# Scale and epsilon of the query and key norms: from VectorE, behind its sum, to GpSimd, in front of its power

### Which function is being tuned?

```python
# layer 2 (stage l2x)
def _rmsnorm(x, w, eps=1e-06):
    var = jnp.mean(xf * xf, axis=-1, keepdims=True)
    return (xf * jax.lax.rsqrt(var + eps)) * w
q = _rmsnorm(x @ Wq + bq, qn_w); k = _rmsnorm(ctx @ Wk + bk, kn_w)
probs = jax.nn.softmax(q @ k.T * scale + mask)
out = (probs @ v) @ Wo
# layer 3 (stage l3x): self attention and attention to ctx, both _gqa
def _ln(x, w, b):
    mu = jnp.mean(x, axis=-1, keepdims=True)
    var = jnp.mean(jnp.square(x - mu), axis=-1, keepdims=True)
    return (x - mu) * jax.lax.rsqrt(var + 1e-05) * w + b
q = _ln(linear_fp8(ln_out, wq), qln_w, qln_b); k = _ln(...)
core = softmax(q @ k.T * scale) @ v
out = fp8(concat([core, cross]) / smooth) @ wproj.T * scale
x = x + jnp.tanh(g_xattn[3]) * out
```

### What does the change do?

GpSimd reads the raw sums, applies the scale and epsilon in a `tensor_scalar` of its own into the same tile, waits for it by its step semaphore, and then takes the power. VectorE's semaphore for the unit is set by the sum, and its own `tensor_scalar`, with the wait for the sum in front of it, is gone. The arithmetic and the other instructions are as before.

```diff
@@ GpSimd, power(u)
                     pool.wait_ge(s["stat_ready"], r + 1)
                     if r >= 2:
                         pool.wait_ge(s["norm_ready"], r - 1)
+                    st.mark(pool.tensor_scalar(uve[r % 2][:, :], usum[r % 2][:, :], 1.0 / P,
+                                               1e-6 if f.biased else EPS, ALU.mult, ALU.add))
+                    st.wait()
                     pool.tensor_tensor(urs[r % 2][:, :], uve[r % 2][:, :], neg_half[:, 0:4],
                                        ALU.pow).then_inc(s["rs_ready"], 1)
@@ VectorE, mean_square(u)
-                    link(v.tensor_reduce(usum[r % 2][:, :], squared, AX.X, ALU.add))
-                    v.tensor_scalar(uve[r % 2][:, :], usum[r % 2][:, :], 1.0 / P, 1e-6 if f.biased else EPS,
-                                    ALU.mult, ALU.add).then_inc(s["stat_ready"], 1)
+                    v.tensor_reduce(usum[r % 2][:, :], squared, AX.X, ALU.add).then_inc(s["stat_ready"], 1)
```

### Where does the old version spend its time?

One profiled execution on the slowest core, in us unless ns is written; L12 is line 12 of the kernel. 1 busy time (PEld: TensorE's weight loads), 2 busy tenths in 40 slices (PEclk: granted clock), 3 DMA queues, 4 the chain that ended last, 5 costly groups with the idle time before them and its releaser, 6 DMA issues.

```text
span 1329.1 us, 23540 instructions
## 1 busy us (share of the span) xinstructions
PE 1250.3 (94%) x7122; PEld 1047.7 (79%) x7122; DVE 966.7 (73%) x2457; ACT 812.7 (61%) x2055; POOL 671.1 (50%) x720
## 2 busy tenths in 40 slices
PE   6999999999899999999999899999998999999895
PEld 3556888887588888888986678888887888888785
DVE  7997665677686878664765778787778787876744
ACT  6965222233676767665644776776777877785353
POOL 1111555553343435353433576567677766755453
PEclk9999999999999999999999999999999999999898
DMA  6224455452331321328653990002311100042383
GB/s 241 87 96 131 145 171 176 135 155 74 133 109 44 123 75 65 125 76 318 207 179 119 322 321 2 1 1 64 127 39 50 33 33 33 33 149 87 101 313 111
DMA packets 90139, 159.62 MB, mean 120 GB/s; under 512 B 9324, under 2 KB 50953, under 8 KB 89515
## 3 DMA queue, kind: packets, MB, share of 16 engines
q1 hardware_dynamic: 82811, 144.55, 32.9%
q0 software_dynamic: 6640, 12.67, 2.9%
q10 hardware_dynamic: 576, 1.05, 0.2%
HBM read 103.86 MB, written 58.17 MB: 122 GB/s over the span
## 4 chain that ended last, share of the span: by engine, by line
PE 57%; DVE 16%; issue 9%; POOL 6%; DMA 5%; ACT 5%; SPq 1%; ACTq 0%; POOLq 0%; DVEq 0%
PE ps L1657 9%; PE ps L1799 8%; PE ps L1772 7%; PE ps L1750 6%; PE ps L1817 6%; PE ps L1671 4%; PE ps L1782 4%; POOL urs L1186 3%; PE ps L1761 3%; PE ps L1494 3%; PE ps L2037 3%; DVE usum L3359 2%; DMA rows_out<-tile_y,tile_to 2%; DVE uve L3360 1%; ACT probs L2554 1%
## 5 line engine op out<-in xcount | busy, mean ns | idle before, releaser
L1193 POOL TENSOR_TENSOR probs<-probs,prec 128x512 f32<-128x512 f32 x192 | 202.1, 1053 | 274.3 <-DVE prec L3395 274.2
L2554 ACT ACTIVATE probs<-ps,nmax 128x256 f32<-128x256 f32 x384 | 178.9, 472 | 183.1 <-DVE nmax L3388 120.2
L1772 PE MATMUL ps<-k_feat,q_feat 128*128 128x256 f32 x768 | 197.7, 380 | 1.3 <-ACT probs L2554 0.7
L1799 PE MATMUL ps<-probs_t,v_tok 128*128 128x256 f32 x768 | 197.7, 380 | 0.2 <-ACT ob L2573 0.2
L1186 POOL TENSOR_TENSOR urs<-uve,neg_half 128x4 f32<-128x4 f32 x136 | 137.6, 1012 | 42.3 <-DVE uve L3360 31.2
L1772 PEld LDWEIGHTS ps<-k_feat,q_feat 128*128 128x128 f32 x768 | 135.9, 190 | 15.8 <-issue 3.1
L1799 PEld LDWEIGHTS ps<-probs_t,v_tok 128*128 128x128 f32 x768 | 130.9, 190 | 10.4 <-ACT probs_t L2563 0.4
L1782 PE MATMUL ps<-ident,probs 128*128 128x128 f32 x768 | 116.4, 274 | 17.8 <-ACT probs_t L2563 16.1
L1782 PEld LDWEIGHTS ps<-ident,probs 128*128 128x128 f32 x768 | 91.8, 140 | 52.3 <-issue 25.6
L2563 ACT ACTIVATE probs_t<-ps 128x512 f32<-128x512 f32 x192 | 115.6, 602 | 2.1 <-PE ps L1782 2.1
L2453 ACT ACTIVATE gated<-ps 128x512 f32<-128x512 f32 x48 | 28.7, 598 | 137.8 <-PE ps L1657 137.8
(11 more groups left out here) (498 smaller groups left out, 3404.2 us busy)
## 6 DMA issues: line engine op xcount, KB each, us to landing
rows_in<-zero_rows SPq DMA_DIRECT2D x3, 5200.0 KB, 35.9
mid_more_w<-in_l2f_w SPq DMA_DIRECT2D x14, 768.0 KB, 6.8
tile_w<-in_l3f_w SPq DMA_DIRECT2D x21, 385.5 KB, 6.5
mid_rows<-mid_zero SPq DMA_DIRECT2D x6, 1040.0 KB, 5.4
w<-in_l1f_w SPq DMA_DIRECT2D x24, 256.0 KB, 4.9
spread_w<-we_dram SPq DMA_DIRECT2D x16, 384.0 KB, 3.6
mid_w<-in_l2f_w SPq DMA_DIRECT2D x8, 768.0 KB, 7.1
kv_cross<-kv_out SPq DMA_DIRECT2D x20, 256.0 KB, 2.0
```

Source lines behind the costliest of these rows:

```text
L1193: pool.tensor_tensor(p3, p3, spread(prec[g % 3][:, :], [P, TB, S]), ALU.mult)\
L1772: mm = pe.matmul(ps[g % 2][:, j * S:(j + 1) * S], q_feat[:, h, j * P:(j + 1) * P], k_feat[:, kv, :], start=True, stop=True)
L1799: mm = pe.matmul(ps[6][:, 0:S], v_tok[:, tb, kv * P:(kv + 1) * P], probs_t[g % 2][:, tb, :], start=tb == 0, stop=tb == TB - 1)
L2554: ins = act_e.activation(probs[g % 4][:, j, :], ps[g % 2][:, j * S:(j + 1) * S], ACT.Exp, bias=nmax[g % 3][:, j:j + 1], **kw, accum_out=ps ...
```

### How fast was the old version?

| | |
|---|---|
| measured time, median of 3 | 1332.58 us (1331.32 to 1336.85) |
| span of the profiled execution | 1329.1 us |
| busy: TensorE, weight loads, VectorE, ScalarE, GpSimd | 94%, 79%, 73%, 61%, 50% |
| chain that ended last: TensorE, VectorE, issue, GpSimd | 57%, 16%, 9%, 6% |
| the power, GpSimd, 128x4, x136 | 137.6 us busy, mean 1012 ns |
| the probabilities' scaling, GpSimd, 128x512, x192 | 202.1 us busy, mean 1053 ns |
| the unit's multiplication, VectorE, from PSUM, x80 | 55.3 us busy, mean 692 ns |
| a constant written by GpSimd, 128x32 | 127 ns |

### Did it help?

Run time went up by 0.96%.

The changed kernel takes 1347.41 us (1345.88 to 1347.77, 4 runs) against 1334.71 us of the kernel before in the same series: a ratio of 1.0096, 95% interval 1.0073 to 1.0118, 12.7 us slower. The profiled execution has a span of 1344.2 us against 1329.1 us.

A forecast was written before the change was run, and what follows sets the result against it. It took TensorE to bound l2x, and TensorE alternating with a VectorE-GpSimd loop l3x. A gain of at most 6.7 us, likely half, nearly cancelled a 3 us loss: 1332 us, range 1324 to 1342 us.

The forecast's parts named there:

- the power is held by GpSimd and not by the sum: l3x, usual unit: the power waits for GpSimd's scaling of the probabilities, ending 829.74 us; the power begins at 829.84.
- The price of the new operation: GpSimd, before the power: 0.12 to 0.2 us plus about 0.05 us wait, making the power about 0.1 us later.
- a third of 96: l3x units in the chain that pay for the later power: 32 x 0.1, or 3 us lost.
- The gain set against it: l3x: maxima some 0.45 us earlier, TensorE waits 15 times for transposed probabilities: at most 6.7 us, likely half.
- The bound that TensorE's waits for the norms and the maxima: l3x: TensorE's waits that norms and maxima can touch, 9.9 and 8.2 us, are the most a gain can reach.
- The rival told ahead: l3x: GpSimd operation costs 0.45 us or more, loop 0.35 us longer on 32 units; chance of slower by over 0.5%: 0.26.
- the other attention stage, l2x, gives nothing: l2x: TensorE alone bounds it, waits run through matmuls only; nothing expected from its 40 units beyond the first microseconds.

### Why was the prediction wrong?

The change was forecast to give 1332 us, no loss and no gain; the kernel took 1347.41 us. The main cause, shown by the runs: in l3x (self attention and the attention to the context, 690 to 1185 us) the steps of the changed kernel run at the pace of a loop, VectorE's reciprocal, GpSimd's scaling of the probabilities, the power, VectorE's multiplication of the unit, VectorE's next work, the next reciprocal. The change put its operation between the scaling and the power, on the engine that runs both. The gap between the two and the length of the stage move together (the gap: median in l3x; the stage: first to last multiplication of a unit, in the profiled execution; the time: median of all executions):

| kernel | gap, us | l3x, us | time, us |
|---|---|---|---|
| no scale and epsilon on either engine | -0.043 | 479.6 | 1320.87 |
| before: on VectorE | 0.105 | 487.4 | 1334.71 |
| changed: on GpSimd | 0.244 | 500.3 | 1347.41 |
| on GpSimd, done twice | 0.394 | 512.2 | 1365.63 |

From before to the change the gap grows by 0.139 us, 12.4 us over the 89 of 96 units in which the power directly follows the scaling, and the stage by 12.9 us. With the change in the other attention stage, l2x, alone the kernel took 1334.51 us, against 1332.68 us before the change in the same series. In a round of the changed kernel VectorE waits 1.22 us for the power and then runs without a gap to the next reciprocal, and GpSimd's next scaling starts right behind that. The gap and the stage do not move one to one everywhere: leaving the operation out on both engines took 0.148 us off the gap, 13 us over 89 units, and the stage became only 7.8 us shorter. That suggests that in the kernel before the loop was only part of what set the pace; what the other part is stays open.

Point by point:

- That the power is held by GpSimd and not by the sum was right. VectorE's step took 0.527 us in the median because it ended only with the scaling; at its quickest it took 0.170 us. Taking it away lowered VectorE's busy time in l3x from 377.5 to 334.0 us, and all of that turned into waiting: 52.4 us of waits for the power became 113.4.
- The price of the new operation was right in kind and somewhat low. It was estimated at 0.12 to 0.2 us and about 0.05 us for its wait, 0.1 us net of the gap that was there; it lasts 0.19 us, costs 0.28 us from its start to the power's, and 0.14 us net. Its wait was the low term: some 0.13 us.
- The step that failed is the count of units that pay for the later power: "a third of 96" lay on the chain of waits by the forecast, 32 x 0.1 = 3 us. No row was given for the third; the power's share of the chain before, 6.6% of the stage, amounts to 32 powers of 1.01 us. But the chain follows one path, and its share counts only the units that happen to lie on it. The better row was there: VectorE waited for the power in 93 units of the stage (52.4 us). A multiplication that waits in 93 of 96 units, behind a power that follows another GpSimd operation at once, says that nearly every unit can pay: 89 x 0.139, or 12.4 us, close to the stage's 12.9 us. With 89 units and no gain against them, even the forecast price of 0.1 us gives a loss of 8.9 us.
- The gain set against it, earlier maxima and so at most 6.7 us, likely half, less waiting of TensorE for the transposed probabilities, did not come: that wait is 8.2 us before and 9.0 us after. In self attention it fell from 1.6 to 0.3 us, in the attention to the context it rose from 6.6 to 8.8. The maxima do start right behind the sum now, but ScalarE's wait for them over the stage grew from 112.8 to 122.1 us, so on the whole no gain reached it.
- The bound that TensorE's waits for the norms and the maxima, 9.9 and 8.2 us, are the most that a gain can reach speaks of gains only; no run went beyond it (without the operation on either engine the stage was 7.8 us shorter). TensorE, busy for 95% of the stage, hid none of a longer loop: its idle time grew from 22 to 30 us, and the stage by 12.9 us.
- The rival told ahead, 1344 us, had the right mechanism, a longer loop. That its time came close is luck, as its two sizes were wrong in opposite ways: it took a dear operation (0.35 us) in 32 units, 11 us, and it was a cheap one (0.14 us net) in 89, 12.4 us.
- That the other attention stage, l2x, gives nothing was right for the change (255.0 against 254.5 us). The reason given, that its chain runs through matmuls only, was too strong: between 330 and 575 us of the kernel before the power held 4.1% of that chain and VectorE's sums 3.0%. And l2x is not insensitive: with the operation done twice on GpSimd it took 261.7 us, and without it on either engine 250.8 us.

### What carries over to other kernels?

Moving a small operation from a busier engine to a less busy one is judged by the loop that it lies in, not by the busy shares: 0.19 us of work, 0.14 us net, put between two operations that follow each other on the same engine was paid here in nearly every round, while the 0.53 us taken away had mostly been waiting for that engine already. To count the rounds that pay, take the number of times that the consumer waits (93 of 96 here) before the share of the chain. That count served here for a loop made longer; for a shorter one, with the operation left out on both engines, it promised too much (13 us, where the stage gave back 7.8). And before an operation is moved ahead of another to shorten such a loop, look which instructions of the other engine will then run beside it.

### What did the runs show of the hardware?

- A VectorE multiplication of 128x512 f32 with both inputs in SBUF takes 0.69 us alone, and 1.52 us when it starts together with GpSimd's scaling of 1.04 us: it ends about 0.5 us after the scaling does. In the kernels before and after the change four of the 16 such multiplications took 1.76 us, each started together with another GpSimd operation on SBUF, of 1.28 us, and ended 0.5 us after it. The same multiplication with its large input in PSUM took 0.69 us beside the scaling. With the power put ahead of the scaling everywhere in l3x, the 16 key units that are loaded from memory met the scaling so, and the kernel took 1347.74 us, as with the change alone; with these units left in the old order it took 1337.71 us. The Trainium skill's "GPSIMD Engine Reference" (section Specifications) says that GpSimd's SBUF interfaces are shared with VectorE and names as contenders VectorE's instructions in a two-port mode and those with two SBUF inputs; the trace agrees on the second, with 1.52 against 0.69 us. The 128x4 scale and epsilon on VectorE, with one SBUF input, took 0.170 us where GpSimd was free or all but done and 0.527 us in the median, ending 0.03 us after GpSimd's scaling; that would fit the first, but no trace shows in which mode it runs. The sums of squares, one SBUF input, stay at 0.66 to 0.69 us beside the same scaling.
- On GpSimd a 128x4 operation with two constants takes 0.19 us in the record, 0.15 us from start to start without a wait behind it, and 0.28 us with the wait that a dependent operation needs. So of the 0.28 us that the change put between scaling and power some 0.13 us are its wait. Whether the power could follow without that wait was not tried.
